# Maxima of unnormalized sums, the norm's factor folded into the division, and the third unit's quantization between x's chunks

**Profile.** How to read it: one execution, slowest core, us unless ns; L and a number is a source line. 1 busy time by engine, 2 the same in 40 slices (tenths; PEclk the granted TensorE clock), 3 DMA queues, 4 the chain that set the end, 5 groups by cost and what they waited for, 6 DMA issues and landing times.

```text
span 1727.9 us, 27313 instructions; the slowest of 8 cores (1714.9 to 1727.9 us)
## 1 busy us (share of the span) xinstructions
PE 1533.0 (89%) x9004; PEld 899.3 (52%) x9004; DVE 1559.7 (90%) x2009; ACT 1460.8 (85%) x1174; POOL 83.3 (5%) x108
## 2 busy tenths in 40 slices
PE   3578778999989999999999999999999999889994
PEld 2354343444434443488644444688444445678884
DVE  2757898999999999999999999999999999999994
ACT  4723665999988888999989999999899999788994
POOL 0000000000000000000011111000111110000000
PEclk9688889999999999999999999999999999999997
DMA  8920181444434433456688877667877775567415
GB/s 279 322 89 1 49 190 57 154 155 152 149 120 146 134 127 130 147 181 215 215 178 167 184 179 183 182 214 218 188 179 161 184 180 166 160 204 185 165 69 195
DMA packets 66028, 283.19 MB, mean 164 GB/s; under 512 B 6752, under 2 KB 23904, under 8 KB 40288
## 3 DMA queue, kind: packets, MB, share of 16 engines
q1 hardware_dynamic: 53472, 239.49, 42.1%
q0 software_dynamic: 12416, 41.95, 15.4%
HBM read 247.86 MB, written 50.33 MB: 173 GB/s over the span
## 4 chain that ended last, share of the span: by engine, by line
PE 29%; DVE 25%; issue 24%; DMA 10%; ACT 10%; DVEq 1%; SPq 1%; ACTq 0%
PE bank L604 9%; PE bank L584 7%; PE bank L582 7%; ACT ABS L618 6%; DMA WST<-wuA 5%; DVE WQ L910 5%; DMA WST<-wdA 4%; DVE WQ L929 3%; DVE ABS L866 2%; DVE WQ L923 2%; DVE Q L981 2%; ACT WST L621 1%; DMA PAGES<-xprev 1%; DVE PAGES L992 1%; DVE ABS L876 1%
## 5 line engine op out<-in xcount | busy, mean ns | idle before, releaser
L582 PE MATMUL bank<-XQ,WQ 128*128 128x512 bf16 x1984 | 754.5, 380 | 23.5 <-DVE WQ L929 23.5
L584 PE MATMUL bank<-XQ,WQ 128*128 128x512 bf16 x1984 | 754.4, 380 | 0.0
L621 ACT ACTIVATE WST<-WST 128x2048 bf16<-128x2048 uint16 x192 | 474.3, 2489 | 0.0
L604 PE MATMUL bank<-WQ,PAGES 128*128 128x256 bf16 x4096 | 461.0, 274 | 4.0 <-DVE WQ L929 2.3
L910 DVE SCALAR_TENSOR_TENSOR WQ<-WST,WINV 128x2048 f16<-128x2048 f32 x192 | 439.1, 2289 | 12.2 <-issue 3.0
L604 PEld LDWEIGHTS bank<-WQ,PAGES 128*128 128x128 bf16 x4096 | 399.6, 98 | 59.8 <-issue 9.6
L618 ACT ACTIVATE ABS<-WST 128x2048 bf16<-128x2048 bf16 x192 | 361.7, 1907 | 46.1 <-DMA WST<-wuA 22.3
L582 PEld LDWEIGHTS bank<-XQ,WQ 128*128 128x128 bf16 x1984 | 194.4, 98 | 269.0 <-issue 45.6
L584 PEld LDWEIGHTS bank<-XQ,WQ 128*128 128x128 bf16 x1984 | 194.4, 98 | 224.2 <-issue 2.9
L929 DVE TENSOR_TENSOR WQ<-WQ,WEM 128x4096 bf16<-128x4096 f16 x96 | 219.8, 2290 | 5.2 <-DVE WQ L923 5.2
L628 ACT ACTIVATE WQ<-WQ 128x2048 bf16<-128x2048 uint16 x93 | 177.5, 1908 | 48.5 <-DVE WQ L910 48.1
(11 more groups left out here) (160 smaller groups left out, 1155.9 us busy)
## 6 DMA issues: line engine op xcount, KB each, us to landing
WST<-wgA SPq DMA_DIRECT2D x64, 1024.0 KB, 5.5
WST<-wuA SPq DMA_DIRECT2D x64, 1024.0 KB, 7.4
WST<-wdA SPq DMA_DIRECT2D x64, 1024.0 KB, 6.8
resd<-scr POOLq DMA_DIRECT2D x64, 256.0 KB, 7.4
scr<-PB POOLq DMA_DIRECT2D x21, 512.0 KB, 4.9
PAGES<-xprev SPq DMA_DIRECT2D x16, 512.0 KB, 13.2
PAGES<-xown SPq DMA_DIRECT2D x16, 512.0 KB, 15.5
resd<-PAGES SPq DMA_DIRECT2D x32, 256.0 KB, 4.0
```

The source lines that it names most:

```text
L582: h.matmul(psG(n, hf)[:], wq[:, c * 128:(c + 1) * 128], xs, start=(c == 0), stop=(c == NC - 1))
L584: mm = h.matmul(psU(n, hf)[:], wq[:, 2048 + c * 128:2048 + (c + 1) * 128], xs, start=(c == 0), stop=(c == NC - 1))
L604: mm = h.matmul(dst, qslot(g, c)[:, kk * 128:(kk + 1) * 128], w3[:, :, c, :], start=(c == 0), stop=(c == NC - 1))
L621: h.activation(lobf(wtile(v, i)), lo16(wtile(v, i)), Act.Copy, scale=STICKY).then_inc(w_stk, 1)
```

**Timings so far.**

| | us |
|---|---|
| the profiled execution | 1729.44 |
| its span, slowest core | 1727.9 |
| timed runs | 1727.85, 1819.5, 1825.18 |
| TensorE busy | 1533.0 (89%) |
| VectorE busy | 1559.7 (90%) |
| ScalarE busy | 1460.8 (85%) |

**Reference program.**

```python
def _quantize_mx(x, ebits, mfrac, emax_elem, max_norm):
    shp = x.shape
    xb = x.reshape(shp[:-1] + (shp[-1] // BLOCK, BLOCK))
    amax = jnp.max(jnp.abs(xb), axis=-1, keepdims=True)
    sexp = jnp.floor(jnp.log2(jnp.where(amax == 0, 1.0, amax))) - emax_elem
    sexp = jnp.clip(sexp, -SCALE_EMAX, SCALE_EMAX)
    scale = jnp.exp2(sexp)
    q = _quantize_elem(xb / scale, ebits, mfrac, max_norm) * scale
    return q.reshape(shp)
...
gate = _mx_linear(x, w_gate)
up = _mx_linear(x, w_up)
inter = jax.nn.silu(gate) * up
return _mx_linear(inter, w_down)
...
x = _layernorm(x + attention(x), axis=-1)
x = _layernorm(x + ffn(x), axis=-1)
```

**Change tried.** The residual sums stay unnormalized in memory. Magnitudes and running maxima are taken of them in float32, in the same loop as the residual adds and the square sums; each half's maximum is multiplied once by 1/std (`top`) and cut to bfloat16 (`top_high`). `combine` multiplies 1/std into the inverse of the block's power of two, and `x_div` uses that product. The turned chunks get 1/std as a factor per row in `turn_copy`, now four activations of 128 columns; for it 1/std is transposed (`turn_std`, `std_column`). The steps of the third unit's `quantize(2)` move: `weight_max` and `weight_pow` ahead of x's chunks, `weight_div`, `weight_round` and `weight_clip` between chunks 6 and 12. The declarations of semaphores are left out below.

```diff
@@ -243,6 +243,12 @@
         negb = YB[:, 580:644].bitcast(BF16)
         pex = [YB[:, 644 + 128 * i:772 + 128 * i] for i in range(2)]
 
+        xmax = XQ[:, 0:2 * T].bitcast(F32)
+        xtop = XQ[:, 2 * T:4 * T].bitcast(F32)
+        rabs = [XQ[:, (4 + i) * T:(5 + i) * T].bitcast(F32) for i in range(4)]
+        comb, rst = PB[:, 0:2 * HT], PB[:, 2 * HT:2 * HT + 8]
+        std_bank = (bank[0], bank[3])
+
         turned = [words(a, 512) for a in (0, 512, 1024, 1536, 6656, 7168)]
 
         ytx = XQ[:].bitcast(F32).rearrange("p (j q r m) -> p j q r m", q=4, r=2, m=256)
@@ -406,7 +412,7 @@
                              start=True, stop=True).then_inc(w_perm, 1)
 
                 def perm_x(hf):
-                    h.wait_ge(x_run, (hf + 1) * (NC - 1))
+                    h.wait_ge(ln_hi, hf + 1)
                     if hf > 0:
                         h.wait_ge(x_max, hf)
                     h.matmul(psI[:], swapb[:], IRUN[:, hf * HT:(hf + 1) * HT], start=True, stop=True).then_inc(x_perm, 1)
@@ -422,7 +428,9 @@
 
                     c, hf = n % NC, n // NC
                     tb = turn_bank(n)
-                    h.wait_ge(ln_nrm, n + 1)
+                    h.wait_ge(r_ev, n + 1)
+                    if n < 2:
+                        h.wait_ge(ln_col, 2)
                     if n >= NC + 8:
                         h.wait_ge(t_cp, n)
                     elif n >= 4:
@@ -516,36 +524,47 @@
 
                 h.wait_ge(wat_cast, 4)
                 h.wait_ge(neg_set, 1)
-                for hf in range(2):
-                    h.wait_ge(o_cp, hf + 1)
-                    h.wait_ge(m_lo, hf + 1)
-                    for c in range(NC):
-                        n = hf * NC + c
-                        if n >= 4:
-                            h.wait_ge(r_ev, n - 3)
-                        h.matmul(rbank[n % 4][:], wob[:, c * 128:(c + 1) * 128], obf[:, hf * HT:(hf + 1) * HT],
-                                 start=True, stop=False)
-                        h.matmul(rbank[n % 4][:], negb, mhi[hf], start=False, stop=False)
-                        h.matmul(rbank[n % 4][:], negb, mlo[hf], start=False, stop=True).then_inc(r_mm, 1)
-
-                for hf in range(2):
-                    for c in range(NC):
-                        n = hf * NC + c
-                        h.wait_ge(r_sq, n + 1)
-                        h.matmul(bank[1 + hf][:], onesh_s, lsq[n % 4], start=(c == 0),
-                                 stop=(c == NC - 1)).then_inc(ln_sum, 1)
-                        if n == 4:
-                            perm_weights(2)
-                        if n == 20:
-                            perm_weights(3)
-                h.wait_ge(r_ev, 2 * NC)
+                def square_sum(n):
+                    h.wait_ge(r_sq, n + 1)
+                    h.matmul(bank[1 + n // NC][:], onesh_s, lsq[n % 4], start=(n % NC == 0),
+                             stop=(n % NC == NC - 1)).then_inc(ln_sum, 1)
+
+                def turn_std(hf):
+                    h.wait_ge(ln_std, hf + 1)
+                    if hf > 0:
+                        h.wait_ge(r_ev, 2 * NC)
+                    for q in range(4):
+                        mm = h.transpose(std_bank[hf][:, q * 128:(q + 1) * 128], rstd[hf][:, q * 128:(q + 1) * 128], ident_s)
+                    mm.then_inc(ln_turn, 1)
+
+                for n in range(2 * NC):
+                    hf, c = n // NC, n % NC
+                    if c == 0:
+                        h.wait_ge(o_cp, hf + 1)
+                        h.wait_ge(m_lo, hf + 1)
+                    if n >= 4:
+                        h.wait_ge(r_ev, n - 3)
+                    h.matmul(rbank[n % 4][:], wob[:, c * 128:(c + 1) * 128], obf[:, hf * HT:(hf + 1) * HT],
+                             start=True, stop=False)
+                    h.matmul(rbank[n % 4][:], negb, mhi[hf], start=False, stop=False)
+                    h.matmul(rbank[n % 4][:], negb, mlo[hf], start=False, stop=True).then_inc(r_mm, 1)
+                    if n == 1:
+                        perm_weights(2)
+                    if n >= 4:
+                        square_sum(n - 4)
+                for n in range(2 * NC - 4, 2 * NC):
+                    square_sum(n)
+                turn_std(0)
+                turn_std(1)
+                for n in range(6):
+                    turn(n)
                 perm_x(0)
-                for n in range(NC):
+                perm_x(1)
+                for n in range(6, 12):
                     turn(n)
-                perm_x(1)
-                for n in range(NC, NC + 8):
+                perm_weights(3)
+                for n in range(12, NC + 8):
                     turn(n)
-                h.wait_ge(ln_var, 2)
                 h.wait_ge(t_cp, NC + 8)
 
                 h.wait_ge(w_q, 2)
@@ -694,7 +713,11 @@
                         h.wait_ge(d_turn[n % 6], 16 * (n // 6))
                     elif n < 4:
                         h.wait_ge(r_mm, 2 * NC)
-                    h.activation(turned[n % 6], turn_bank(n)[:], Act.Copy).then_inc(t_cp, 1)
+                    for q in range(4):
+                        k = 4 * (n // NC) + q
+                        done = h.activation(turned[n % 6][:, q * 128:(q + 1) * 128], turn_bank(n)[:, q * 128:(q + 1) * 128],
+                                            Act.Copy, scale=rst[:, k:k + 1])
+                    done.then_inc(t_cp, 1)
 
                 def cast_xp(c):
                     h.wait_ge(d_x[c], 16)
@@ -710,18 +733,25 @@
                     h.wait_ge(ln_rec, hf + 1)
                     h.activation(rstd[hf], var[hf], Act.Sqrt).then_inc(ln_std, 1)
 
-                def norm_abs(hf, c):
-                    n = hf * NC + c
-                    h.wait_ge(ln_nrm, n + 1)
+                def row_abs(n):
+                    hf, c = n // NC, n % NC
+                    h.wait_ge(r_ev, n + 1)
                     if c == 0:
-                        dst = IRUN[:, hf * HT:(hf + 1) * HT]
+                        dst = xmax[:, hf * HT:(hf + 1) * HT]
                     else:
-                        if c >= 3:
-                            h.wait_ge(x_run, hf * (NC - 1) + c - 2)
-                        elif hf > 0:
-                            h.wait_ge(x_run, NC - 1)
-                        dst = IABS[:, (c % 2) * HT:(c % 2 + 1) * HT]
-                    h.activation(dst, hi_of(ihalf(c, hf)), Act.Abs).then_inc(x_abs, 1)
+                        if hf > 0 or c > 4:
+                            h.wait_ge(x_run, hf * (NC - 1) + max(c - 4, 0))
+                        dst = rabs[c % 4]
+                    h.activation(dst, ihalf(c, hf), Act.Abs).then_inc(x_abs, 1)
+
+                def top_high(hf):
+                    h.wait_ge(ln_top, hf + 1)
+                    h.activation(IRUN[:, hf * HT:(hf + 1) * HT], hi_of(xtop[:, hf * HT:(hf + 1) * HT]), Act.Copy
+                                 ).then_inc(ln_hi, 1)
+
+                def std_column(hf):
+                    h.wait_ge(ln_turn, hf + 1)
+                    h.activation(rst[:, 4 * hf:4 * hf + 4], std_bank[hf][:, 0:512:128], Act.Copy).then_inc(ln_col, 1)
 
                 for c in range(4):
                     cast_xp(c)
@@ -776,24 +806,21 @@
                     weight_abs(2, i)
                 h.wait_ge(o_tr, 8)
                 h.activation(obf[:, HT:2 * HT], bank[0][:], Act.Copy).then_inc(o_cp, 1)
-                for n in range(4):
+                for n in range(2 * NC):
                     square(n)
-                for i in range(2):
-                    weight_sticky(2, i)
-                for n in range(4, NC + 6):
-                    square(n)
-                    if n in (9, 12):
-                        weight_abs(3, (n - 9) // 3)
-                root(0)
-                for c in range(NC):
-                    norm_abs(0, c)
-                    if c < NC - 6:
-                        square(NC + 6 + c)
+                    row_abs(n)
+                    if n in (2, 4):
+                        weight_sticky(2, (n - 2) // 2)
+                    if n in (24, 28):
+                        weight_abs(3, (n - 24) // 4)
+                    if n == 2 * NC - 6:
+                        root(0)
                 root(1)
-                for c in range(NC):
-                    norm_abs(1, c)
-                    turn_copy(c)
-                for n in range(NC, NC + 8):
+                top_high(0)
+                std_column(0)
+                top_high(1)
+                std_column(1)
+                for n in range(NC + 8):
                     turn_copy(n)
                 weight_sticky(3, 0)
                 for n in range(NC + 8, 2 * NC):
@@ -940,10 +967,10 @@
                                     Alu.bitwise_xor, Alu.bitwise_and).then_inc(x_inv, 1)
 
                 def x_div(c):
-                    h.wait_ge(x_inv, 2)
+                    h.wait_ge(ln_comb, 2)
                     if c > 0:
                         h.wait_ge(xq_c, c)
```

(76 more changed lines are left out.)

**Forecast.** Stores queued behind loads that wait for divisions were the bound: release near 240 us, 24 to 29 us of transfers, TensorE near 267, first product about 297 instead of 278.3; so 1727.9 us becomes 1746, range 1730 to 1764.

**After the run.** The edit cost 1.4% of the run time.

| | us |
|---|---|
| before, median of five runs | 1727.85 |
| after, median of five runs | 1756.38 |
| ratio after to before | 1.0139, 95% interval 1.0099 to 1.0179 |
| after, the profiled execution and its span | 1750.37, 1748.8 |

The kernel became slower by 1.4%, about 24 us (17 to 31 us by the interval). The medians are over all runs; the ratio leaves out those in which one die ran at a lower clock, so it is the number to go by.

A forecast was written before the change was run, and what follows sets the result against it.

The forecast's parts named there:

- the start of x's quantization: On VectorE, after sums, reciprocal, roots, exchange and factor: x's quantization starts near 213 us instead of 234.5.
- the loop of sums: On TensorE, three matmuls and one float32 square sum per residual chunk, 1.51 us each, ending at about 198 us.
- the stretch up to the first division of x: Reciprocal, roots, exchange across halves and the factor, between the sums and x's quantization: an estimated 15 us.
- Slower by about 18 us: Whole kernel: from 1727.9 us to 1746, range 1730 to 1764; chance 0.88 within 2%, 0.10 slower by over 2%.
- The divisions release the stores near 240 us: Sync queue: unit 4's loads, ahead of the turned x's stores, wait for the third unit's divisions, moved from 175.3 us.
- 18 stores and 1 MB of weights: DMA before TensorE's gate and up products: 4.7 MB plus 1 MB, 29 us at 197 GB/s, perhaps 24 at better.
- From TensorE's start to the first product 30 us: TensorE from near 267 to about 297 us: 96 matmuls 20.8 us, eight turns about 5, a few at lower clock.
- VectorE ends with x 13 us earlier: VectorE: x's quantization, 40.9 us plus some 7 us of the third unit, ends near 262 us, 13 us earlier.
- that case: If x's quantization on VectorE were the path, the kernel would take about 1714 us; the prediction said it isn't.
- VectorE idles for 30 us and nothing gives it back: VectorE, before the first gate product: idles 30 us, and nothing later gives this back.
- The way to end not slower: Six stores in flight move far faster without other traffic, TensorE starts by 250 us, and the time is 1726 us.

**Why the prediction held in its mechanism and missed in its terms.**

The main cause: the changed kernel is 1.4% slower because the third weight unit's two divisions (`weight_div`), moved between x's chunks, hold up the sync queue. There the two loads of unit 4 wait for them, and the stores of the turned (transposed) x stand behind these loads. TensorE starts the gate and up products only after 24 turned copies, which need these stores to free their six buffers. On the slowest core the first store left at 247.2 us instead of 217.0, and as a mean of the cores VectorE's first gate product came at 303.2 instead of 277.4 us. With these two loads issued behind the 24th store, and everything else of the change kept, the first product came at 271.2 us and the time was 0.9971 times that of the kernel before instead of 1.0139 times; with the two divisions put ahead of x's chunks and the queue left as it was, it was 0.9981 times.

The step that failed is the start of x's quantization, forecast near 213 us and measured at 220.3 us: the loop of sums ahead of it and the stretch up to the first division of x were both sized too small. These 7 us passed through the divisions and the queue to the first product, forecast at about 297 us and measured at 304.9.

The prediction's points, one by one (times of the slowest core where nothing else is said):

- Slower by about 18 us, 1746 us within 1730 to 1764. Right in direction, and the median lies within the range: it was 1756.4 us, the profiled execution 1750.4, and by the ratio the time moved by 24 us (17 to 31). The forecast was some 6 us too small.
- x's quantization starts near 213 us. This step failed, by 7 us: it started at 220.3. Two terms were mis-sized. The first is the end of the loop of residual sums and square sums, priced as bound by TensorE at 1.51 us a chunk, with its end near 198 us. Up to 189 us TensorE kept that pace. Then it waited 0.72, 0.77 and 1.74 us for ScalarE's squares. Between them ScalarE had two magnitudes of a weight tile (1.90 and 1.89 us) and the first square root with its table load (0.63 and 1.28 us), just after a wait of 4.04 us for VectorE's adds, which stood behind the first reciprocal (3.35 us). The prediction priced none of these in the loop. The last three square sums took 4.5 us instead of 2.6 (three of 0.86), at a mean granted clock of 0.62. So the sums ended at 202.4 us. The second term is the stretch from there to x's quantization, 17.7 us and not 15: six turns stand ahead of the first exchange of maxima on TensorE, and VectorE waited 5.58 us for it.
- The divisions release the stores near 240 us. Right in mechanism: the second division ended at 246.8 us and the first store left at 247.2. The 7 us are those of the step above, handed on.
- 18 stores and 1 MB of weights take 24 to 29 us, counted with 197 GB/s and better. The length was right: 27.4 us from the first store at 247.24 us to TensorE's first product matmul at 274.7. The terms were not: 6.9 MB moved in this stretch and not 5.7, at a mean of 253 GB/s and not 197, and the two errors partly cancel, which is luck. The rate was not even either, 86 GB/s up to 250 us and 328 in the 5 us behind it.
- From TensorE's start to the first product 30 us. Right, 30.2 us (274.7 to 304.9). Of this, 2.1 us are the low clock: ten matmuls took 0.43 us instead of 0.22.
- VectorE ends with x 13 us earlier. It was 7.6 us, short by the late start; from its first to its last step x took 47.5 us, as forecast (40.9 and 7). It earned nothing in the changed kernel, as forecast too. Freed of the queue it was worth some 5 us (ratio 0.9971, interval 0.9934 to 1.0008), not the 14 us named for that case.
- VectorE idles for 30 us and nothing gives it back. It was 37.2 us; the prediction's own times, x done near 262 us and the first product at 297, make 35. The stretch from the first product to the last down matmul was 1418.6 us beside 1421.3 as a mean of the cores, so all but 2.7 us of it was not given back.
- The way to end not slower, TensorE starting by 250 us because six stores in flight move fast. It didn't happen: the first store left only at 247.2 us and took 7.13 us to land in the chain, and the 24th copy ended at 274.3 us.

The prediction put the costlier copies, four activations where there was one, at nothing. With one activation for each copy again the first product came 4.3 us earlier as a mean of the cores, and the time was 1.0153 times that of before (1.0081 to 1.0225), not apart from 1.0139. Some 2.6 of the 4.3 us lie between the first store and TensorE's start, 2.0 behind it. Between the products a turn, its copy and the six matmuls beside them took 2.07 us with four activations (1.15 us of copy) and 1.73 us with one (0.60 us), so TensorE's own work hid the larger part of the copy.

What the float32 maxima cost by themselves was not run; the results bound it, since with the two loads behind the 24th store the kernel that has them takes at most 1.0008 times the time before, by the interval. The third unit's placement alone on the kernel before was not run either. By the order of its program it would not end: ScalarE has a copy between two magnitudes of x there, and the seventh copy would wait for a store, the store for the division, and the division for x's maxima, which need the next magnitude.

**What to carry to other kernels.**

When work is moved later, look for everything that waits on its semaphores, and then for everything that stands behind those waits in the same queue: a DMA queue that issues in order passes a wait on to transfers that have nothing to do with it. The busy shares hardly move in such a case (VectorE 90% to 88%); the queue's own waits point to the cause. The length of a wait alone doesn't: the kernel before had one of 101.9 us for a division in the same queue, and it held up no store, as no copy was ready until 217.0 us. What counts is whether something that is ready stands behind the wait, here six turned copies from 218 to 247 us. And a stage that ends earlier is worth nothing until the other condition of the next stage, here 24 turned copies, is met as early: with the divisions early x was ready by 265.6 us and the products still came at 276.9.

**What was not expected of the hardware.**

- Six copies made ahead of time didn't shorten the stretch from the first store to TensorE's start. With six full buffers waiting since before 220 us (stores from 247.24 us) it took 27.4 us, and with the loads behind the 24th store and copies made as the stores went, that store left 27.28 us behind the first (213.97 us). But the two aren't alike otherwise: the first moved 6.9 MB in that time (253 GB/s), part of it unit 4's weights, and the second 5.9 MB (217 GB/s). With one activation for each copy it was 24.1 us (249.63 to 273.69 us). In the kernel before, the first store left at 217.0 us and the first product matmul came at 242.2, 25.2 us later.
- Four activations of 128 columns take 1.15 us in a row, one of 512 columns 0.60 us in the chain (0.62 us by the mean before). A factor per row that is given in four pieces thus nearly doubles a copy.
- TensorE's granted clock had fallen by the start of the products, and which wait lets it fall stays open. The turns between 260 and 270 us, with TensorE busy for 5.69 us of the 10, had 0.99; from 270 to 275 us it was busy for 1.25 us of the 5, and in the whole window 270 to 280 us the clock was 0.50, the lower level of 1.2 GHz. The first ten matmuls of the products took 0.43 us each, the later ones 0.22 at a clock of 1.00. That is 10 x 0.21 = 2.1 us of the way to the first product. In the kernel before, TensorE also stood idle just ahead of its first product matmul, for 3.79 us beside 3.75 here, and there the clock was 1.00 and the matmuls took 0.22 us from the start; it had been busy without a gap from 232.4 to 238.4 us. No run here separates the two cases.
